# Attention over 4096 entities: numerator and row sums in two column halves of TensorE, walls added by Vector in pairs and by DMA

## The chip, the cores and the metric

The kernel runs on the 8 cores of one Trainium2 chip. Each core takes 512 of the 4096 rows; the cores exchange nothing. The metric is the device time of the slowest core in microseconds. The runs before the change have a median of 70.72 us.

## What is computed

One layer of graph attention, an ELU, a residual and a layer norm. With `x` (4096 x 64), 4096 entities of 64 features, and a 0/1 matrix `adj` (4096 x 4096):

```python
Wh, We = x @ W, entity_embs @ W
scores = (Wh @ a1)[:, None] + (We @ a2)[None, :]
e = where(scores > 0, scores, 0.2 * scores)
e = where(adj > 0, e, -9e15)
attention = softmax(e, axis=1)
x = layernorm(x + elu(attention @ entity_embs + x))
```

## The kernel before

Everything is transposed: entities lie on the 128 partitions and the core's 512 rows `i` in the free dimension. The 4096 entities are 32 tiles of 128. `adj` arrives by seven DMAs on the GpSimd queue (`LOADS`, tiles of 4, 4, 4, 4, 8, 4, 4), 128 KB per tile. `build_walls` (L336, Vector) turns a load into bf16 walls, 0 or 2^90.

The 32 tiles are cut into four groups of 4, 4, 8 and 16 (`GROUPS`). Each group has its own row of maxima, `m_row`, for the softmax; when a group ends, sums collected so far are rescaled. To find a group's maxima, TensorE counts levels (`count_levels` L669, a bf16 product with 128 weight columns and 512 moving columns per tile; `count_all` L658), Scalar makes `reached` (L531), TensorE makes `level_row` (L681 to L687), Scalar copies `low_row` (L538), and Vector makes `m_row` (L348). `max_columns` (L703, L705) then gives Scalar the factor `rescale` (L542).

Per tile the rest is a chain over four engines. `add_walls` gives `m_wall` = `m_row` + wall: even tiles on Vector (L356), odd tiles on GpSimd (L303), except that Vector adds two tiles at once at tiles 0 and 16 (`PAIRED`), and that tiles 22, 24, 26, 28, 30 are added by two accumulating DMAs on GpSimd's queue (L289). `make_z` (L369, Vector) makes `z`, in a ring of 6 buffers. Scalar takes the exponential, `prob` (L574, float32, 128 x 512). TensorE adds the tile to the group's sums: the weights are `ent` (128 entities x 65, the 65th column being ones, so that it gives the row sums), the moving operand is `prob`. The trace shows a float32 product as two passes, each with its own weight load (two records). Groups 0, 1 and 2 use the banks `numer[0]` and `numer[1]` in turn (`sums`, L714). Group 3 splits each tile in two halves of 256 columns (`half_sums`, L726), one in a `numer` bank and one in `absent`; for the last six tiles (`HALF_TILES`) all first halves come before all second halves, and `turn_last(0)` stands between them.

When a group is complete, Scalar copies its sums to `numer_sb` (`copy_sums`, L548, 65 x 512), TensorE turns them by four transposes (`turn_sums`, L750, in the order of slots `TURN_SLOT`), and Vector adds them to `acc` (`take_sums`, L386) after Scalar has scaled the old ones (`scale_sums`, L558). The last group is copied and turned in halves (`copy_last` L596, `turn_last` L738), and the closing part runs per half: Vector's `add_rows`, `norm_rows`, `scale_rows` (L408 to L442) with Scalar's `exp_rows` and `root_rows` between, then the DMA of `out`.

The order on every engine is written out by hand. TensorE's main loop goes over slots `t`; in a slot come `max_columns`, `count_levels`, `count_all`, `level_row`, then the sums of tile `t - 1` (`LAG` = 1), then `turn_sums`. Scalar's loop has `prob(t)` first in slot `t`, then whatever the slot tables name. Vector's loop goes in steps of two tiles: walls, `take_sums`, `add_walls(t + 2)`, `make_z(t + 1)`, `make_z(t + 2)`.

Of the kernel before, what the change touches and what calls it, by code (L numbers as in the profile page):

```python
# [36 lines left out]
COPY_SLOT = (6, 14, 20)  # L37
TURN_SLOT = (8, 15, 22)
# [8 lines left out]
HALF_TILES = 6  # L47
BY_DMA = ((22, 24, 26), (28, 30))
# [3 lines left out]
def gat_layernorm(nc, adj_t, x_t, x_rows, ent_rows, w_a, out):  # L52
# [24 lines left out]
    BY_DVE = [0] + list(range(2, TILES, 2))  # L77
    LATE = START[G - 1]
    PAIRED = (0, LATE)
    BY_POOL = [t for t in range(3, TILES, 2) if t - 1 not in PAIRED]  # L80
    DMA_OF = {t: k for k, tiles in enumerate(BY_DMA) for t in tiles}
    BY_DVE = [t for t in BY_DVE if t not in DMA_OF]
# [7 lines left out]
    with ExitStack() as ctx:  # L90
# [27 lines left out]
        numer_sb = sb("numer_sb", [FE, N_I], F32)  # L118

        ent = sb("ent", [P, TILES, FE], F32)  # L120
# [8 lines left out]
        ident = sb("ident", [P, P], F32)  # L129
        ident_bf = sb("ident_bf", [P, P], BF16)  # L130
# [49 lines left out]
        consts_made = sem("consts_made")  # L180
        x_less_made = sem("x_less_made")
# [39 lines left out]
        m_wall_by_pool = sem("m_wall_by_pool")  # L221
# [24 lines left out]
        y_out_made = sem("y_out_made")  # L246

# [20 lines left out]
        def _(pool):  # L268
# [22 lines left out]

            for t in BY_POOL:
                if t == LATE + 3:
                    pool.wait_ge(m_wall_by_dve, BY_DVE.index(LATE) + 1)
                    add_by_dma(0)
                if t == LATE + 7:
                    add_by_dma(1)
                if t - 1 in DMA_OF:
                    pool.wait_ge(z_made, t - YR + 1)
                else:  # L300
                    pool.wait_ge(m_wall_by_dve, BY_DVE.index(t - 1) + 1)
                pool.wait_ge(walls_made, LOAD_OF[t] + 1)
                nc.gpsimd.tensor_tensor(m_wall[:, t % YR, :], m_row[:, GROUP_OF[t] % 2, :], tile_of(wall, t),  # L303
                                        ALU.add).then_inc(m_wall_by_pool, 1)

        @block.vector
        def _(dve):
# [4 lines left out]
            nc.vector.memset(eps[:, :], EPS).then_inc(consts_made, 1)  # L312
            dve.wait_ge(ident_made, 1)
            nc.vector.tensor_copy(ident_bf[:, :], ident[:, :]).then_inc(ident_bf_made, 1)

# [35 lines left out]
            def add_walls(t):  # L351
                g = GROUP_OF[t]
                n = 2 if t in PAIRED else 1
# [6 lines left out]
            def make_z(t):  # L360
                if t >= ZR:
                    dve.wait_ge(prob_made, t - ZR + 1)
                if t in BY_POOL:
                    dve.wait_ge(m_wall_by_pool, BY_POOL.index(t) + 1)
                elif t in DMA_OF:
# [38 lines left out]
            def add_rows(n, bank):  # L404
# [3 lines left out]
                nc.vector.tensor_tensor(acc[:, part, :], bank[:, 0:CC * FE].rearrange("p (c f) -> p c f", f=FE),  # L408
# [105 lines left out]
            add_rows(1, lev)  # L514
# [5 lines left out]
        def _(act):  # L520
# [71 lines left out]
            def copy_last(n, bank):  # L592
                part = slice(n * CUT, (n + 1) * CUT)
                act.wait_ge(sums_made, G + n)
                act.wait_ge(sums_turned, G - 1)
                nc.scalar.copy(numer_sb[:, part], bank[0:FE, part]).then_inc(sums_copied, 1)  # L596
# [14 lines left out]
            copy_last(0, numer[(G - 1) % 2])  # L611
            exp_rows(0)
            copy_last(1, absent)
# [5 lines left out]
        def _(pe):  # L619
# [88 lines left out]

            def sums(t):
                g = GROUP_OF[t]  # L710
                if t == START[g] and g >= 2:
                    pe.wait_ge(sums_copied, g - 1)
                pe.wait_ge(prob_made, t + 1)
                mm = nc.tensor.matmul(numer[g % 2][0:FE, :], ent[:, t, :], prob[:, t, :],  # L714
                                      start=t == START[g], stop=t == START[g + 1] - 1)
                if t == START[g + 1] - 1:
                    mm.then_inc(sums_made, 1)

            def half_sums(t, n):
                if t == LATE:  # L720
                    pe.wait_ge(sums_copied, G - 2)
                    pe.wait_ge(reached_made, G)
                pe.wait_ge(prob_made, t + 1)
                bank = (numer[(G - 1) % 2], absent)[n]
                part = slice(n * CUT, (n + 1) * CUT)
                mm = nc.tensor.matmul(bank[0:FE, part], ent[:, t, :], prob[:, t, part], start=t == LATE, stop=t == TILES - 1)  # L726
                if t == TILES - 1:
                    mm.then_inc(sums_made, 1)

            def turn_last(n, bank):  # L730
                pe.wait_ge(sums_copied, G + n)
                if n == 0:
                    pe.wait_ge(acc_made, G - 2)
                else:
                    pe.wait_ge(rescale_made, G - 1)
                for c in range(CC):
                    at = n * CC + c
                    mm = nc.tensor.transpose(bank[:, c * FE:(c + 1) * FE], numer_sb[:, at * P:(at + 1) * P], ident[0:FE, 0:FE])  # L738
                mm.then_inc(last_turned, 1)

            def turn_sums(g):
                pe.wait_ge(sums_copied, g + 1)
# [22 lines left out]
            for t in range(TILES - HALF_TILES + LAG):  # L765
# [13 lines left out]
                if LAG <= t < LATE + LAG:  # L779
                    sums(t - LAG)  # L780
# [45 lines left out]
```

## Time and profile before

| | us |
|---|---|
| median of 3 runs | 70.72 (70.65 to 71.09) |
| the profiled execution | 70.44 |
| its span, slowest core | 68.4 (the cores: 66.7 to 68.4) |
| busy: TensorE products | 56.0 (82% of the span) |
| busy: Vector | 50.8 (74%) |
| busy: Scalar | 41.1 (60%) |
| busy: GpSimd | 23.3 (34%) |

All times in the rows are microseconds from the start of the span, unless marked ns. PE is TensorE's products, PEld its weight loads, DVE Vector, ACT Scalar, POOL GpSimd. The execution is longer than its span by some 2 us that lie around it. The busy time of TensorE is modelled: a product's record holds some 0.17 us of latency behind the streaming, so passes that follow one another overlap in the records, and their pitch is read from their starts.

### The profile page before, as it was taken

The numbers are of one execution on the slowest core, as the hardware profiler recorded it, in microseconds if no ns is written. First come the engines' busy times: TensorE is split into PE (matmuls) and PEld (weight loads), VectorE is DVE, ScalarE is ACT, GpSimd is POOL, SyncE is SP. The second block draws the span as 40 slices with busy tenths as digits, with TensorE's granted clock in tenths as the row PEclk, the third lists the DMA queues.
The fourth block names the chain that finished last, engine by engine and source line by source line (L and its number), as shares of the span: only waits on it lengthen the run. The fifth ranks groups of instructions, "written<-read, shape, count | busy, mean of one in ns | idle before, by whom it ended". The sixth has DMA issues, their size and how long they took to land.

```text
span 68.4 us, 932 instructions; the slowest of 8 cores (66.7 to 68.4 us)
## 1 busy us (share of the span) xinstructions
PE 56.0 (82%) x252; PEld 26.8 (39%) x254; DVE 50.8 (74%) x128; ACT 41.1 (60%) x104; POOL 23.3 (34%) x30
## 2 busy tenths in 40 slices
PE   2969999897989719899599999999999999991000
PEld 1247732232573113322246333355666663641000
DVE  3019796895959099979999948979775999268850
ACT  3400860974474608999986599529996799214220
POOL 5009930000006006606336600868999800000000
PEclk9999999999999999999999999999999999999955
DMA  0898899999999999899900000087180000000011
GB/s 0 184 253 178 155 101 163 139 163 151 175 180 177 192 153 192 141 187 180 189 7 0 0 0 0 0 126 104 23 131 10 0 0 0 0 0 0 0 43 38
DMA packets 2853, 6.38 MB, mean 93 GB/s; under 512 B 352, under 2 KB 1504, under 8 KB 2720
## 3 DMA queue, kind: packets, MB, share of 16 engines
q0 software_dynamic: 1680, 4.85, 45.4%
q1 hardware_dynamic: 1024, 1.21, 7.4%
q10 hardware_dynamic: 144, 0.27, 1.4%
q8 instruction: 2, 0.03, 0.2%
q14 instruction: 3, 0.02, 0.1%
HBM read 9.73 MB, written 0.13 MB: 144 GB/s over the span
## 4 chain that ended last, share of the span: by engine, by line
PE 40%; DMA 30%; DVE 9%; ACT 9%; issue 5%; POOL 3%; DVEq 0%; ACTq 0%
DMA adj<-adj_t 25%; PE numer L714 12%; PE numer L726 11%; PE absent L726 8%; PE absent L669 5%; DMA wa<-w_a 5%; ACT prob L574 4%; ACT thermo L525 3%; POOL adj L279 3%; PE turned L750 1%; DVE stats L430 1%; PE aux L633 1%; DVE z L369 1%; DVE m_row L348 1%; DVE h L415 1%
## 5 line engine op out<-in xcount | busy, mean ns | idle before, releaser
L303 POOL TENSOR_TENSOR m_wall<-m_row,wall 128x512 bf16<-128x512 bf16 x14 | 16.8, 1338 | 23.0 <-DVE m_wall L356 23.0
L574 ACT ACTIVATE prob<-z,s_bias 128x512 f32<-128x512 f32 x32 | 22.0, 717 | 4.3 <-DVE z L369 4.3
L369 DVE SCALAR_TENSOR_TENSOR z<-s1p,s_kink,m_wall 128x512 f32<-128x512 f32 x27 | 19.4, 747 | 1.1 <-POOL m_wall L303 0.9
L714 PE MATMUL numer<-prob,ent 128*65 128x512 f32 x32 | 15.6, 601 | 0.0
L726 PE MATMUL numer<-prob,ent 128*65 128x256 f32 x32 | 9.2, 383 | 0.0
L669 PE MATMUL absent<-wall,thermo 128*128 128x512 bf16 x31 | 7.9, 380 | 1.6 <-DVE wall L336 0.8
L726 PE MATMUL absent<-prob,ent 128*65 128x256 f32 x32 | 8.8, 379 | 0.0
L525 ACT ACTIVATE thermo<-steps_row,s_next 128x128 bf16<-128x128 bf16 x20 | 6.9, 391 | 2.3 <-DVE s_next L465 2.3
L336 DVE TENSOR_SCALAR wall<-adj 128x2048 bf16<-128x2048 bf16 (+1 forms) x7 | 5.4, 769 | 3.3 <-DMA adj<-adj_t 3.3
L622 PE MATMUL numer<-ones_bf 128*128 128x512 bf16 x14 | 5.9, 546 | 1.2 <-DVE eps L312 1.2
L714 PEld LDWEIGHTS numer<-prob,ent 128*65 128x65 f32 x32 | 3.9, 137 | 5.6 <-ACT prob L574 2.3
L627 PE MATMUL turned<-ent,ones 128*128 128x256 f32 x16 | 5.7, 507 | 0.0
L726 PEld LDWEIGHTS numer<-prob,ent 128*65 128x65 f32 x32 | 4.1, 137 | 3.5 <-ACT prob L574 1.2
L323 DVE TENSOR_TENSOR ent_wa<-ent,aux 128x640 f32<-128x640 f32 (+2 forms) x4 | 2.7, 680 | 3.6 <-PE aux L633 3.2
L356 DVE TENSOR_TENSOR m_wall<-m_row,wall 128x512 bf16<-128x512 bf16 (+1 forms) x11 | 5.2, 470 | 0.1
L726 PEld LDWEIGHTS absent<-prob,ent 128*65 128x65 f32 x32 | 4.3, 138 | 2.3
L563 ACT ACTIVATE ent_wa<-ent_wa 128x64 f32<-128x64 f32 x10 | 2.4, 243 | 4.7 <-DVE ent_wa L323 4.7
L279 POOL DMA_DIRECT2D adj<-adj_t x7 | 3.9, 584 | 3.6 <-PE aux L633 3.5
L669 PEld LDWEIGHTS absent<-wall,thermo 128*128 128x128 bf16 x32 | 2.7, 97 | 5.7 <-DVE wall L336 3.0
L627 PEld LDWEIGHTS turned<-ent,ones 128*128 128x128 f32 x16 | 4.2, 262 | 1.0
L531 ACT ACTIVATE reached<-absent,reach_col 128x512 bf16<-128x512 f32 x4 | 2.7, 682 | 2.5 <-PE absent L669 2.5
L348 DVE SCALAR_TENSOR_TENSOR m_row<-low_row,low_width,top 128x512 bf16<-128x512 f32 x4 | 3.0, 744 | 1.5 <-ACT low_row L538 1.0
(92 smaller groups left out, 57.8 us busy)
## 6 DMA issues: line engine op xcount, KB each, us to landing
adj<-adj_t POOLq DMA_DIRECT2D x6, 512.0 KB, 15.1
adj<-adj_t POOLq DMA_DIRECT2D x1, 1024.0 KB, 21.8
ent<-ent_rows SPq DMA_DIRECT2D x2, 325.0 KB, 4.9
wall<-m_row POOLq DMA_DIRECT2D x1, 384.0 KB, 4.7
ent<-ent_rows ACTq DMA_DIRECT2D x1, 260.0 KB, 3.2
wall<-m_row POOLq DMA_DIRECT2D x1, 256.0 KB, 3.8
ent<-ent_rows SPq DMA_DIRECT2D x1, 130.0 KB, 5.6
xt<-x_t SPq DMA_DIRECT2D x1, 128.0 KB, 5.5
```

The source lines that it names most:

```text
L279: pool.dma_start(tile_of(adj, LOAD_AT[v], LOADS[v]), tile_of(adj_t, LOAD_AT[v], LOADS[v])).then_inc(adj_loaded[v], 16)
L303: nc.gpsimd.tensor_tensor(m_wall[:, t % YR, :], m_row[:, GROUP_OF[t] % 2, :], tile_of(wall, t), ALU.add).then_inc(m_wall_by_pool, 1)
L336: nc.vector.tensor_scalar(tile_of(wall, LOAD_AT[v], LOADS[v]), tile_of(adj, LOAD_AT[v], LOADS[v]), 0.0, WALL, ALU.is_le, ALU.mult).then_in ...
L356: nc.vector.tensor_tensor(m_wall[:, t % YR:t % YR + n, :], m_row[:, g % 2, :].unsqueeze(1).to_broadcast([P, n, N_I]), tile_of(wall, t, n). ...
L369: nc.vector.scalar_tensor_tensor(out=z[:, t % ZR, :], in0=s1p[:, :], scalar=s2_kink[:, t:t + 1], in1=tile_of(wall, t) if t in DMA_OF else ...
L525: nc.scalar.activation(thermo[:, t, :], steps_row[:, :], ACT.Relu, bias=s2_next[:, t:t + 1], scale=-1.0).then_inc(thermo_by_act, 1)
L574: nc.scalar.activation(prob[:, t, :], z[:, t % ZR, :], ACT.Exp, bias=s2_bias[:, t:t + 1]).then_inc(prob_made, 1)
L622: nc.tensor.matmul(numer[1][:, :], ones_bf[:, :], ones_bf[:, :].unsqueeze(1).to_broadcast([P, N_I // P, P]), start=True, stop=True)
L627: nc.tensor.matmul(turned[:, 0:PER * F], ones[:, :], ent[:, n * PER:(n + 1) * PER, 0:F], start=n == 0, stop=n == NE - 1, skip_group_check= ...
L669: mm = nc.tensor.matmul(absent[:, :], thermo[:, n, :], tile_of(wall, n), start=n == 0, stop=n == START[g + 1] - 1, skip_group_check=True)
L714: mm = nc.tensor.matmul(numer[g % 2][0:FE, :], ent[:, t, :], prob[:, t, :], start=t == START[g], stop=t == START[g + 1] - 1)
L726: mm = nc.tensor.matmul(bank[0:FE, part], ent[:, t, :], prob[:, t, part], start=t == LATE, stop=t == TILES - 1)
```

## The change

It does five things.

- **Sums.** `sums` and `half_sums` become one function, `sum_alone`, for all tiles. `ent` has 64 columns (no ones). A tile is four float32 products of 256 moving columns: for each half `n` of the 512 rows, the numerator goes to one half of TensorE's weight columns (output partitions 0 to 63 or 64 to 127), and a product with `ones` as 64 weight columns, which gives the row sums, to the other. Even tiles have the numerator in the lower half, odd tiles in the upper. All groups put half `n` in bank `n` of `banks_of(g)`: `numer[0]` and `numer[1]` for groups 0 to 2, `absent` and `lev` for group 3.
- **Banks.** Groups 0 to 2 no longer alternate; `open_group(g)` makes TensorE wait before a group's first tile until the group before is copied (groups 1 and 2), or until `reached` and `rescale` of the last group are made (group 3).
- **Copies and folding.** A copy is two Scalar instructions of 128 x 512, one per bank. The transposes become `fold_chunk`: a product with 128 weight columns from `numer_sb` and `fold` (two identities side by side, added) as the moving operand, and a second with `share` (1/64) that gives one column of row sums. `COPY_SLOT` goes from (6, 14, 20) to (5, 9, 18) and `TURN_SLOT` from (8, 15, 22) to (6, 13, 20).
- **The end.** The last six tiles are no longer ordered by halves; `turn_last(0)` and `turn_last(1)` follow the last tile.
- **Walls.** Vector adds tiles 0 to 23 in twelve pairs, GpSimd adds none; tiles 24 to 31 are added by two DMAs of four tiles each, both issued once Vector has added tile 16.

```diff
-COPY_SLOT = (6, 14, 20)
-TURN_SLOT = (8, 15, 22)
+COPY_SLOT = (5, 9, 18)
+TURN_SLOT = (6, 13, 20)
...
-BY_DMA = ((22, 24, 26), (28, 30))
+BY_DMA = ((24, 25, 26, 27), (28, 29, 30, 31))
...
+        def banks_of(g):
+            return (absent, lev) if g == G - 1 else (numer[0], numer[1])
...
-            for t in BY_POOL:
...
+            pool.wait_ge(m_wall_by_dve, BY_DVE.index(LATE) + 1)
+            for n in range(len(BY_DMA)):
+                add_by_dma(n)
...
-                n = 2 if t in PAIRED else 1
+                n = 2
...
             def copy_sums(g):
-                act.wait_ge(sums_made, g + 1)
                 if g >= 1:
                     act.wait_ge(sums_turned, g)
-                nc.scalar.copy(numer_sb[:, :], numer[g % 2][0:FE, :]).then_inc(sums_copied, 1)
+                for n in range(2):
+                    act.wait_ge(sums_made, 2 * g + n + 1)
+                    nc.scalar.copy(numer_sb[:, n, :], banks_of(g)[n][:, :]).then_inc(sums_copied, 1)
...
+            def add_up(at, n, half, col, weights, moving):
+                g = GROUP_OF[at]
+                out = banks_of(g)[n][half * F:(half + 1) * F, col * CUT:(col + 1) * CUT]
...
+                return nc.tensor.matmul(out, weights, moving[:, n * CUT:(n + 1) * CUT], start=first, stop=False, skip_group_check=True)
...
+            def open_group(g):
+                if g == G - 1:
+                    pe.wait_ge(reached_made, G)
+                    pe.wait_ge(rescale_made, G - 1)
+                elif g >= 1:
+                    pe.wait_ge(sums_copied, 2 * g)
+
+            def sum_alone(t):
+                pe.wait_ge(prob_made, t + 1)
+                for n in range(2):
+                    if t % 2 == 0:
+                        numerator(t, n, 0)
+                        add_up(t, n, 1, 1, ones[:, 0:F], prob[:, t, :])
+                    else:
+                        add_up(t, n, 0, 1, ones[:, 0:F], prob[:, t, :])
+                        mm = numerator(t, n, 1)
+                        if t + 1 in START:
+                            mm.then_inc(sums_made, 1)
...
+            def fold_chunk(bank, c):
+                n = c // CC
+                at = c % CC * P
+                nc.tensor.matmul(bank[:, c * FE:c * FE + F], numer_sb[:, n, at:at + P], fold[:, :], start=True, stop=True)
+                return nc.tensor.matmul(bank[:, c * FE + F:(c + 1) * FE], numer_sb[:, n, CUT + at:CUT + at + P], share[:, :],
+                                        start=True, stop=True)
...
                 for c in range(CH):
-                    mm = nc.tensor.transpose(turned[:, c * FE:(c + 1) * FE], numer_sb[:, c * P:(c + 1) * P], ident[0:FE, 0:FE])
+                    mm = fold_chunk(turned, c)
...
-            for t in range(TILES - HALF_TILES, TILES):
-                half_sums(t, 0)
-            for t in range(TILES - HALF_TILES, TILES):
-                half_sums(t, 1)
-                if t == TILES - 4:
-                    turn_last(0, turned)
-            turn_last(1, lev)
+            turn_last(0, turned)
+            turn_last(1, top)
```

## Rows read from the trace of the kernel before

**Rows 1.** The chain that ended last: start, length, what.
```profile
31.99 1.14 DVE wall L336
...
33.18 1.90 PE absent L669 x8
...
35.94 0.25 PE turned L750 x4
...
40.95 4.35 PE numer L714 x10
...
55.28 0.43 PE absent L726 x2
...
57.48 0.65 PE numer L726 x2
...
60.08 0.14 PE turned L738 x2
60.24 0.30 DVE acc L408
```

**Rows 2.** Two stretches: length, busy time of each engine (instructions), clock, DMA.
```profile
30.20:41.20 11.00, 10.48 (x63) 4.27 (x63) 9.90 (x19) 9.49 (x24) 4.62 (x4) 1.00 0.35 64
41.20:57.40 16.20, 16.20 (x76) 8.76 (x74) 13.88 (x24) 13.11 (x26) 10.45 (x9) 1.00 0.28 41
```

**Rows 3.** Instructions of single lines: ns min/median/max, first and last start, forms.
```profile
L726 PE MATMUL numer<-prob,ent x8: 379/379/431, 56.4 to 58.4; 128*65 128x256 f32 x8
...
L750 PEld LDWEIGHTS turned<-ident,numer_sb x12: 140/142/145, 35.4 to 52.0; 65*128 65x128 f32 x12
...
L627 PEld LDWEIGHTS turned<-ent,ones x16: 190/190/332, 4.9 to 20.1; 128*128 128x128 f32 x16
```

**Rows 4.** Timeline of TensorE: start, length to the last end, line, operation, count.
```profile
13.85 1.04 PE L669 MATMUL absent<-wall,thermo 128*128 128x512 bf16 x4
...
14.82 0.29 PEld L756 LDWEIGHTS s1p<-xt,wa_col 64*128 64x128 f32 x2 [0.42 <-issue]
...
45.13 0.27 PEld L750 LDWEIGHTS turned<-ident,numer_sb 65*128 65x128 f32 x3 [0.29 <-issue]
...
45.47 0.09 PEld L703 LDWEIGHTS lev<-ones_bf,m_row 1*128 1x128 bf16 x1
...
57.48 0.19 PEld L726 LDWEIGHTS numer<-prob,ent 128*65 128x65 f32 x2 [0.47 <-ACT prob L574]
```

**Rows 5.** Timeline around the end of group 0.
```profile
28.43 2.99 PE L714 MATMUL numer<-prob,ent 128*65 128x512 f32 x6
...
29.59 0.71 ACT L574 ACTIVATE prob<-z,s_bias 128x512 f32<-128x512 f32 x1
...
31.39 0.57 ACT L548 COPY numer_sb<-numer 65x512 f32<-65x512 f32 x1
```

**Rows 6.** Groups by line and shape: busy us, mean ns, idle before.
```profile
L369 DVE SCALAR_TENSOR_TENSOR z<-s1p,s_kink,m_wall 128x512 f32<-128x512 f32 x27 | 19.3, 743 | 1.1 <-POOL m_wall L303 0.9
...
L356 DVE TENSOR_TENSOR m_wall<-m_row,wall 128x512 bf16<-128x512 bf16 x9 | 3.8, 417 | 0.1
...
L531 ACT ACTIVATE reached<-absent,reach_col 128x512 bf16<-128x512 f32 x4 | 2.7, 683 | 2.3 <-PE absent L669 2.2
...
L356 DVE TENSOR_TENSOR m_wall<-m_row,wall 128x1024 bf16<-128x1024 bf16 x2 | 1.4, 692 | 0.1
...
L558 ACT ACTIVATE scaled<-turned,rescale 128x65 f32<-128x65 f32 x4 | 0.9, 308 | 0.0
```

**Rows 7.** Timeline of the last passes and the last `y_out`.
```profile
60.04 1.46 PE L726 MATMUL absent<-prob,ent 128*65 128x256 f32 x6
...
66.09 0.29 DVE L442 TENSOR_TENSOR y_out<-centered,rstd 128x128 f32<-128x128 f32 x1 [0.40 <-ACT rstd L609]
```

**Rows 8.** DMA issues: size, microseconds from issue to landing.
```profile
wall<-m_row POOLq DMA_DIRECT2D x1, 384.0 KB, 4.7
...
wall<-m_row POOLq DMA_DIRECT2D x1, 256.0 KB, 3.8
```

More of the change, by code:

```diff
@@ L76, in gat_layernorm @@
     YR = 12
-    BY_DVE = [0] + list(range(2, TILES, 2))
     LATE = START[G - 1]
-    PAIRED = (0, LATE)
-    BY_POOL = [t for t in range(3, TILES, 2) if t - 1 not in PAIRED]
     DMA_OF = {t: k for k, tiles in enumerate(BY_DMA) for t in tiles}
-    BY_DVE = [t for t in BY_DVE if t not in DMA_OF]
+    BY_DVE = [t for t in range(0, TILES, 2) if t not in DMA_OF]
     assert all(t >= LATE + 4 for t in DMA_OF)
@@ L129, in gat_layernorm @@
         ident = sb("ident", [P, P], F32)
+        fold = sb("fold", [P, F], F32)
+        share = sb("share", [P, 1], F32)
         ident_bf = sb("ident_bf", [P, P], BF16)
@@ L312, in _ @@
             nc.vector.memset(eps[:, :], EPS).then_inc(consts_made, 1)
+            nc.vector.memset(share[:, :], 1.0 / F).then_inc(consts_made, 1)
             dve.wait_ge(ident_made, 1)
             nc.vector.tensor_copy(ident_bf[:, :], ident[:, :]).then_inc(ident_bf_made, 1)
+            nc.vector.tensor_tensor(fold[:, :], ident[:, 0:F], ident[:, F:2 * F], ALU.add).then_inc(fold_made, 1)
             def find_wa_col():
@@ L407, in add_rows @@
                 dve.wait_ge(evened, 1)
[L408 removed]
+                nc.vector.tensor_tensor(acc[:, part, :], bank[:, n * CC * FE:(n + 1) * CC * FE].rearrange("p (c f) -> p c f", f=FE),
                                         scaled[:, part, :], ALU.add).then_inc(last_made, 1)
@@ L513, in _ @@
             norm_rows(0)
-            add_rows(1, lev)
+            add_rows(1, top)
             scale_rows(0)
@@ L591, in _, with copy_last @@
                         lay_levels(LEVELS_BY_ACT[EARLY_BY_ACT + n])
-            def copy_last(n, bank):
-                part = slice(n * CUT, (n + 1) * CUT)
-                act.wait_ge(sums_made, G + n)
+            def copy_last(n):
+                act.wait_ge(sums_made, 2 * (G - 1) + n + 1)
                 act.wait_ge(sums_turned, G - 1)
-                nc.scalar.copy(numer_sb[:, part], bank[0:FE, part]).then_inc(sums_copied, 1)
+                nc.scalar.copy(numer_sb[:, n, :], banks_of(G - 1)[n][:, :]).then_inc(sums_copied, 1)
             def exp_rows(n):
@@ L707, in max_columns, with numerator @@
                 mm.then_inc(cols_mm, 1)
+            begun = set()
+            def add_up(at, n, half, col, weights, moving):
+                g = GROUP_OF[at]
+                out = banks_of(g)[n][half * F:(half + 1) * F, col * CUT:(col + 1) * CUT]
+                first = (g, n, half) not in begun
+                begun.add((g, n, half))
+                return nc.tensor.matmul(out, weights, moving[:, n * CUT:(n + 1) * CUT], start=first, stop=False, skip_group_check=True)
+            def numerator(t, n, half):
+                return add_up(t, n, half, 0, ent[:, t, :], prob[:, t, :])
@@ L709, in sums @@
             def sums(t):
                 g = GROUP_OF[t]
[L711 to L728, printed above, removed]
+                if t == START[g]:
+                    open_group(g)
@@ L734, in turn_last @@
                 else:
[L735 to L738, printed above, removed]
+                    pe.wait_ge(m_made, G)
+                for c in range(n * CC, (n + 1) * CC):
+                    mm = fold_chunk(bank, c)
                 mm.then_inc(last_turned, 1)
             def turn_sums(g):
-                pe.wait_ge(sums_copied, g + 1)
+                pe.wait_ge(sums_copied, 2 * (g + 1))
                 if g == 0:
                     pe.wait_ge(ent_sum_made, 1)
+                    pe.wait_ge(fold_made, 1)
+                    pe.wait_ge(consts_made, 6)
                 elif g == 1:
@@ L764, in _ @@
                 add_entities(n)
-            for t in range(TILES - HALF_TILES + LAG):
+            for t in range(TILES + LAG):
                 for g in range(1, G):
```

37 lines of the change are left out of this document (10 added, 27 removed).

## The prediction, made before the changed kernel was run

> **What bounds the kernel now.** I read the page first, then the chain of work that ended last, in order of time, then the stretches and the instructions of single engines. The page shows TensorE as the busiest engine; busy time alone proves nothing, so the chain has to say it. From 33.18 us to 60.08 us the chain stays on TensorE without a break [rows 1]. It is handed over by Vector's building of walls (1.14 us up to 33.14) and handed on to Vector's `add_rows(0)` at 60.24. In that stretch `sums` of one tile takes 0.86 us: ten passes, five tiles, in 4.35 us. A half tile, two passes of 256 columns, takes 0.43 us, so in halves a tile costs the same 0.86. The four turning passes of `turn_sums` take 0.25 us. In the stretches 30.20 to 41.20 and 41.20 to 57.40 TensorE is busy 10.48 of 11.00 and 16.20 of 16.20 us, Vector 9.90 and 13.88, Scalar 9.49 and 13.11, and TensorE's clock is granted in full [rows 2]. So whatever the change adds to TensorE's order after 33 us comes out at the end; what it adds to Vector has to pass some 2 to 3 us of room first. Near the end the stream waits for the last two `prob`: steps of 0.65 us instead of 0.43, twice, 0.44 us lost in all [rows 1].
>
> **The sums.** Before, a tile is one product with 65 weight columns: two passes of 512. After, it is four products with 64 weight columns and 256 moving columns, two passes each: eight passes. A pass of 256 costs 0.215 us (0.43 / 2). If a pass in one column half runs beside one in the other, the eight take four turns: 0.86 us, what it costs now. If they go one by one, it is 8 x 0.215 = 1.72 us. No row shows two passes at once, so these are the two ends. Between them lies a finer question. Where the stream started again after a wait, the first product was 0.052 us longer than the others (431 against 379 ns) and its two loads took 0.19 us together [rows 3, 4]: 0.05 us is a load of 65 columns that nothing covers. In a steady stream it is covered by the pass before. With the halves alternating, a product's first load may have to wait until the pass ahead has left the queue; then each product pays 0.052 us, four per tile, 0.21 us. I take 0.86 us: the tile's two products read different weight columns and write different partitions, and in every steady row of before the load is covered. So the best that this part can do, by the rows, is nothing gained.
>
> **Changes of shape.** Products with 64 weight columns now alternate with full ones (`count_levels`, `level_row`, the folding). Before, the change from full products (the last of four starts at 14.51, streaming 0.21 us to 14.72) to the 64-row product of L756 came with a first load at 14.82, 0.10 us after the array ran dry; and from turning passes (last load 45.26) to the one-row ones the next load is at 45.47, where their own pitch would have put it at 45.33 [rows 4]. So a change costs some 0.10 us and uncovers a load. I take 0.13 us, with 0 and 0.20 as ends. The Trainium skill ("TensorEngine Tiling (Array Packing)", Tiling Modes) says that changing the tiling mode, not merely the tile, drains TensorE. By that rule, the trace agrees at both places, and each boundary below is to be counted.
>
> **Folding.** `turn_sums` had four transposes, one pass each. `fold_chunk` has, for each of four chunks, two products whose weights are 128 columns of float32, each in two passes: 16 passes that stream only 64 columns or one, so the load is the price. Turning loads last 0.14 us each [rows 3] but follow one another at 0.065 (three from 45.13 on, the last at 45.26) [rows 4]; so a load's duration holds 0.08 us of latency. A plain float32 load of 128 columns lasts 0.19 us [rows 3], 0.11 without that latency. 16 x 0.11 = 1.76 us against 0.25, +1.5 us per `turn_sums`; the ends are 16 x 0.065 = 1.04 and 16 x 0.19 = 3.0. I take the middle, from the same kind of load.
>
> **The bank that is no longer alternated.** `open_group(1)` makes `sums(4)` wait until Scalar has copied both banks of group 0, since groups 0 to 2 now share `numer[0]` and `numer[1]`. Before, `sums(3)` to `sums(5)` ran from 28.43 without a pause (six passes in 2.99 us) [rows 5]. The copies stand behind `prob(5)` (29.59 + 0.71) on Scalar, and start some 0.3 us later because Vector's additions are longer (below), at 30.4. Each is 0.57 us, 0.5 in a row: 31.45. `sums(4)` waits from 29.3 until then. Behind it, in TensorE's order: `sums(4)` and `sums(5)` to 33.2; a change, 0.13; `turn_sums(0)`, 1.76, to 35.1; `max_columns`, 0.3; `sums(6)`, 0.86; a change: `count_levels` of the load of eight starts at 36.4 instead of 33.18, +3.2 us.
>
> **On to `sums(10)`.** From there the order is the old one less the old `turn_sums(0)` (-0.25) and with seven changes of shape (+0.9). One wait is new: Scalar's copies of group 1 stand in slot 9 and need `sums(7)`, done at 39.3, so `prob(10)` to `prob(12)`, `scale_sums(1)` (0.9 us) and `find_reached(3)` (0.68) [rows 6] queue behind them: 39.5 + 1.05 + 3 x 0.65 + 0.9 = 43.4, plus 0.68: 44.1, where TensorE would have come at 43.8. +0.3. `sums(10)` therefore starts some 4.35 us later than 40.95 (3.2 - 0.25 + 0.9 + 0.3, with 0.2 for the first loads after the changes).
>
> **On to the last sum.** Two foldings, 2 x 1.5 = 3.0; four changes, 0.5; the two waits for `prob` are gone since TensorE is now far behind Scalar, -0.44, and `turn_last(0)` no longer stands in the stream, -0.14. The last pass of before started at 61.12 (60.04 + 1.46 - 0.38) and streamed to 61.33 [rows 7]. After: 61.33 + 4.35 + 3.0 + 0.5 - 0.6 = 68.6, half 0 being complete two turns, 0.43 us, before it: 68.15.
>
> **The tail.** Before, half 0 was complete at 58.6 while half 1 still ran, and that lead is lost; it is in the sum above. From 68.15: 0.2 until Scalar sees it, 0.57 for the copy, 512 columns wide [rows 5], 0.1, eight folding passes at 0.11 = 0.88, 0.2 to land: `add_rows(0)` at 70.1 against 60.24, +9.85. From there Vector's list of before took 6.14 us to the last `y_out` (60.24 to 66.38) [rows 1, 7]. The second copy stands behind `exp_rows(0)` on Scalar, and copy and folding are 0.2 and 0.65 us longer, of which I put 0.5 under Vector's own work: +0.35, an estimate. In all +10.2 us.
>
> **What is hidden.** Vector adds twelve pairs at 0.69 instead of two pairs and nine singles at 0.42 [rows 6]: +3.1 us, of which only some 0.3 us reaches the start of the copies above; the rest lies under TensorE, which is over 7 us behind Vector at the end (without that cover it would be paid in full). GpSimd's 14 additions go; all that Vector waited for them was 0.9 us [rows 6]. The DMA additions are 1 MB instead of 640 KB. 384 KB took 4.7 us from issue to landing, 256 KB 3.8 [rows 8], so 512 KB should take 5.6 and both some 10 us from about 46.5: 57, while TensorE comes to tile 28 at about 65. `share` and `fold` are made in Vector's idle time before the first load of entities is there.
>
> **Sum.** The profiled execution took 70.44 us (span 68.4; the median of the runs, 70.72, is 0.3 above it). 70.44 + 10.2 = **80.6 us**.
>
> **Rivals.** (a) *Halves at once, but each product's first load uncovered.* +0.21 us per tile for the 28 tiles from `sums(4)` on: +5.9, 86.5 us. [...] Against: no load was uncovered in a steady row. The Trainium skill ("TensorE: Matmul & The Clock Gate", Measured speedup vs the span model) has three column tiles at 2.38 times one. As an estimate from that page, 2.38/3 of the ideal makes a tile 0.86 / 0.79 = 1.08 us, which would give 86.8 us; no run here shows it yet. (b) *One by one.* +0.86 for 28 tiles, 24.1: 104.7 us. For it: nothing in this trace ever ran side by side. (c) *A float32 pass in a column half streams at twice the rate*, 0.43 us a tile. TensorE then leaves the path, but the copies, `turn_sums(0)` and the counting still push `m_row` of group 3 back by 2.3 us, to 43.5; from there Vector needs three more pairs, two `take_sums` and 16 `z` at 0.66, to 58.3; `prob`, sums, copy and folding give 61.3 against 60.24: 71.9 us, and 70.7 with the folding at its low end, no change that can be told. It decides once a tile costs under some 0.5 us. Against: passes of 256 and 512 columns cost in proportion, so the columns set the price. (d) *Cheap folding, free changes of shape*: three foldings at 1.04, half of one in the tail, and eleven or more changes at nothing, -4.1: 76.5.
>
> **Chances.** Forecast 0.45, (a) 0.30, (b) 0.15, (c) 0.06, (d) 0.04. The range 76.5 to 87 holds the forecast, (a) and (d), 0.79. A measurement of this kernel tells about 1% from no change; faster by more than that 0.03, within it 0.03 (both from the low end of (c)), slower 0.94.
>
> **What would show it.** After: passes of 256 columns in pairs with nearly one start, 0.86 us a tile (1.08 for (a), 1.72 for (b), 0.43 for (c)); a pause of TensorE before `sums(4)` of some 2 us, ended by Scalar's copy; `turn_sums` 1.5 to 2 us; about 0.1 us at each change of shape; Vector with long waits for TensorE at `take_sums`; `add_rows(0)` near 70. The forecast is wrong above all if the pitch of a tile isn't 0.86.

## The result, and the profile after

The changed kernel takes 82.41 us (82.05 to 82.76, 4 runs), the one before 70.75 us beside it: ratio 1.164, 95% interval 1.157 to 1.170. It is 11.7 us slower; 80.6 us was forecast, 9.9 us more. The profiled execution took 82.76 us with a span of 79.9 us. Some executions of a kernel are slowed by a lower clock on the cores of one die, and all medians, here and below, leave those out.

The chain of the kernel after that ended last, on its slowest core (start, length, what), answers to [rows 1]:

```profile
25.19 0.04 DVE wall L329
...
31.90 0.96 ACT numer_sb L540 x2
...
32.91 1.95 PE numer L707 x16
34.86 0.36 PE turned L740 x2
35.22 0.17 PE turned L741 x2
...
37.01 1.01 PE numer L707 x8
38.03 1.83 PE absent L660 x8
...
40.88 0.97 PE absent L660 x4
...
46.05 2.74 PE numer L707 x24
48.80 0.37 PE turned L740 x2
...
50.67 1.88 PE numer L707 x16
...
69.30 0.59 ACT numer_sb L587
...
77.58 0.29 DVE y_out L433
```

From 32.91 to 69.28 us the chain is on TensorE alone. L740 and L741 are the two products of `fold_chunk`. A tile has eight passes (`x8`): 1.01 us where it follows another shape, some 0.86 us more for each tile behind it (1.88 for two, 2.74 for three). Three places carry most of the loss. `sums(4)` starts at 32.91 when Scalar's copies end. A `turn_sums` takes 1.87 us (48.80 to 50.67) instead of 0.25. And the first half of the rows is closed only after the last tile.

TensorE's timeline around tile 4 shows the wait and how the passes lie:

```profile
32.91 0.13 PEld L707 LDWEIGHTS numer<-prob,ent 128*64 128x64 f32 x1 [2.15 <-ACT numer_sb L540]
32.91 0.43 PE L707 MATMUL numer<-prob,ent 128*64 128x256 f32 x1 [1.70 <-ACT numer_sb L540]
...
32.92 0.43 PE L707 MATMUL numer<-prob,ones 128*64 128x256 f32 x1
...
33.18 0.38 PE L707 MATMUL numer<-prob,ent 128*64 128x256 f32 x1
```

The numerator and the row sums start within 0.01 us of each other, in both halves of the array, and the next pair follows 0.27 us later, from then on every 0.215. Only the first product after a wait or a change of shape is longer (0.43 against 0.38), which I read as the uncovered load.

The two profiled executions' last `y_out` ends at 66.38 and 77.87; the table below shows where the 11.5 us between them arose. Its first point is Vector's start on the walls of the fourth load (tiles 12 to 15), and its last pass is that of the last tile's second half, taken to the end of its streaming, as in the prediction (start 69.30 and 0.215):

```profile
23.85 0.04 DVE wall L336
...
36.19 0.86 PE absent L669 x4
```

```profile
69.30 0.38 PE L707 MATMUL lev<-prob,ent 128*64 128x256 f32 x1
```

(the first two from the chain of the kernel before, the third from TensorE's timeline after)

| stretch, up to | before | after | lost |
|---|---|---|---|
| the fourth load's walls | 23.85 | 25.19 | 1.3 |
| `count_levels` of the load of eight | 33.18 | 38.03 | 3.5 |
| `sums(10)` | 40.95 | 46.05 | 0.3 |
| the end of the last pass | 61.33 | 69.51 | 3.1 |
| the last `y_out` | 66.38 | 77.87 | 3.3 |

What lies ahead of the fourth load's walls differs from core to core: they begin at 22.15 to 23.86 us on the eight cores before, at 22.05 to 25.52 after, and at 22.84 to 24.60 in a second profiled execution of the changed kernel (`again`). From there to the last `y_out`, which I call the main stretch, the cores agree: 42.53 to 42.57 us before, 52.31 to 53.15 after, in both executions. So the change costs 9.8 us in the main stretch where TensorE keeps its clock to the end, and up to 10.6 where it loses it in the closing. The experiments below are compared by this stretch too, since neither the start nor what lies around the span enters it.

### The profile page after: what moved, and what is told of

Read it like the earlier page. It is cut to its first block, busy times and chain, and to the rows that moved or that the text cites. A ratio compares the mean times of both kernels' runs of the same rounds, so it can differ in the third digit from the quotient of the medians.

```text
span 79.8 us, 1330 instructions; the slowest of 8 cores (76.4 to 79.9 us)
## 1 busy us (share of the span) xinstructions
PE 63.5 (80%) x462; PEld 37.6 (47%) x462; DVE 53.9 (68%) x131; ACT 43.1 (54%) x107; POOL 7.5 (9%) x16
## 4 chain that ended last, share of the span: by engine, by line
PE 48%; DMA 29%; DVE 7%; ACT 7%; issue 4%; POOL 1%; SPq 1%; DVEq 0%; ACTq 0%
DMA adj<-adj_t 21%; PE numer L707 15%; PE absent L707 9%; PE lev L707 8%; DMA ent<-ent_rows 8%; PE turned L740 5%; PE absent L660 5%; PE turned L741 3%; ACT prob L566 2%; ACT numer_sb L587 1%; POOL adj L280 1%; ACT thermo L516 1%; ACT numer_sb L540 1%; PE top L740 1%; DVE m_wall L349 1%
## 5 line engine op out<-in xcount | busy, mean ns | idle before, releaser
L707 PE MATMUL numer<-prob,ent 128*64 128x256 f32 x64 | 16.4, 389 | 1.7 <-ACT numer_sb L540 1.7
L707 PE MATMUL numer<-prob,ones 128*64 128x256 f32 x64 | 16.3, 389 | 0.0
L707 PEld LDWEIGHTS numer<-prob,ent 128*64 128x64 f32 x64 | 7.8, 136 | 4.5 <-ACT numer_sb L540 2.1
L707 PE MATMUL absent<-prob,ent 128*64 128x256 f32 x32 | 9.6, 381 | 0.0
L707 PE MATMUL absent<-prob,ones 128*64 128x256 f32 x32 | 9.6, 381 | 0.0
L707 PE MATMUL lev<-prob,ent 128*64 128x256 f32 x32 | 9.5, 379 | 0.0
L707 PE MATMUL lev<-prob,ones 128*64 128x256 f32 x32 | 9.5, 379 | 0.0
L707 PEld LDWEIGHTS numer<-prob,ones 128*64 128x64 f32 x64 | 7.8, 136 | 3.2 <-issue 1.3
L349 DVE TENSOR_TENSOR m_wall<-m_row,wall 128x1024 bf16<-128x1024 bf16 x12 | 8.2, 687 | 0.1
L740 PE MATMUL turned<-fold,numer_sb 128*128 128x64 f32 x28 | 5.9, 292 | 0.3 <-ACT numer_sb L587 0.3
```

The lines of the kernel that those rows point to most:

```text
L349: nc.vector.tensor_tensor(m_wall[:, t % YR:t % YR + n, :], m_row[:, g % 2, :].unsqueeze(1).to_broadcast([P, n, N_I]), tile_of(wall, t, n). ...
L707: return nc.tensor.matmul(out, weights, moving[:, n * CUT:(n + 1) * CUT], start=first, stop=False, skip_group_check=True)
L740: nc.tensor.matmul(bank[:, c * FE:c * FE + F], numer_sb[:, n, at:at + P], fold[:, :], start=True, stop=True)
```

## The experiments

All times are medians, and the ratio is to the kernel before, run beside them. "Main stretch" is the lowest and highest of the eight cores, in the profiled execution. The changed kernel itself was run again beside others:

| kernel | us | ratio (95%) | main stretch |
|---|---|---|---|
| `again`: the changed kernel, unedited | 81.61 | 1.151 (1.146 to 1.156) | 52.31 to 53.15 |
| `not_in_turn` | 82.32 | 1.166 (1.151 to 1.181) | 53.15 to 53.99 |
| `one_half` | 90.00 | 1.275 (1.263 to 1.287) | 61.01 to 61.48 |
| `fold_twice` | 92.39 (one run) | 1.31 (no interval) | 62.18 to 64.18 |
| `one_transpose` | 78.53 | 1.111 (1.103 to 1.119) | 49.75 to 50.26 |
| `copy_early` | 80.52 | 1.141 (1.132 to 1.151) | 51.46 to 52.54 |
| `halves_last` | 80.08 | 1.132 (1.127 to 1.138) | 50.90 to 51.47 |
| `walls_only` (on the kernel before) | 71.78 | 1.012 (1.008 to 1.017) | 43.47 to 43.51 |
| `walls_back` | 82.65 | 1.168 (1.160 to 1.176) | 52.42 to 53.23 |
| `ent65` | 81.19 | 1.150 (1.137 to 1.164) | 52.32 to 53.13 |
| `pairs` | 78.61 (two runs) | 1.11 (no interval) | 49.76 to 50.66 |
| `combo` | 81.11 | 1.148 (1.140 to 1.157) | 50.36 to 53.80 |

> The changed kernel itself, unedited, so that the three kernels beside it can be compared with it on one chip. 82.4 us.

It is the unedited kernel with which the others are compared below: 81.61 us, ratio 1.151, where the first measurement gave 1.164. The main stretch is the same in both, and the walls of the fourth load begin at 24.60 us on the latest core here, at 25.52 there: the 0.8 us between the two medians go with the start. Differences of 1% in the medians of kernels that weren't run side by side are therefore not read; the main stretch decides.

**Both products in one half.**

```diff
                     if t % 2 == 0:
                         numerator(t, n, 0)
-                        add_up(t, n, 1, 1, ones[:, 0:F], prob[:, t, :])
+                        add_up(t, n, 0, 1, ones[:, 0:F], prob[:, t, :])
                     else:
-                        add_up(t, n, 0, 1, ones[:, 0:F], prob[:, t, :])
+                        add_up(t, n, 1, 1, ones[:, 0:F], prob[:, t, :])
```

> The changed kernel, but a tile's numerators and its row sums go to the same column half (even tiles the lower, odd tiles the upper), so that the two products of a pair cannot run side by side. Theory (passes in different halves run side by side, passes in one half one after the other, in program order): a tile takes 8 x 0.215 = 1.72 us instead of 0.86, some 28 tiles on the path, so 82.4 + 24 = 106 us. Rival (the queue looks ahead, so that a tile in one half runs beside the next tile in the other): 0.86 us a tile where tiles follow one another, and a time near 82.4 to 90 us.

90.0 us: not the 106 of the theory, and the upper end of the rival's 82.4 to 90. The chain of this kernel and TensorE's timeline say why:

```profile
41.50 1.87 PE numer L707 x8
...
50.26 3.71 PE numer L707 x24
```

```profile
66.27 0.65 PE L707 MATMUL absent<-prob,ent 128*64 128x256 f32 x2
66.76 0.59 PE L707 MATMUL absent<-prob,ones 128*64 128x256 f32 x2
67.19 0.38 PE L707 MATMUL lev<-prob,ent 128*64 128x256 f32 x1
67.19 0.43 PE L707 MATMUL absent<-prob,ones 128*64 128x256 f32 x1
```

A tile that stands alone takes 1.87 us: its passes run one after the other. Where tiles follow one another each further one costs 0.92 us ((3.71 - 1.87) / 2). The timeline shows how: tile 20, in the lower half, starts at 66.27, and the first product of tile 21 (`absent<-prob,ones`, the line at 67.19 with 0.43), in the upper half, starts beside tile 20's third product. So (b) of the rivals holds inside a half and nowhere else. The next tile doesn't start beside the first product of the one ahead: it starts half a tile behind it, ahead of one product that stands before it in the program. Nine times on TensorE's path a tile follows another shape; at 0.86 us each that is an estimated 7.7 us, most of the 8.7 us (52.31 to 61.01) by which the main stretch grew, and 0.06 us for every further tile is the rest.

**Not in turn.**

```diff
                 for n in range(2):
                     if t % 2 == 0:
                         numerator(t, n, 0)
-                        add_up(t, n, 1, 1, ones[:, 0:F], prob[:, t, :])
...
+                for n in range(2):
+                    if t % 2 == 0:
+                        add_up(t, n, 1, 1, ones[:, 0:F], prob[:, t, :])
```

(and the same for odd tiles)

> The changed kernel, but within a tile both products of one column half stand before both of the other (in the order of the program A A B B instead of A B A B). Theory in the form that passes start in program order, at most one step ahead: only the last pass of one half overlaps the first of the other, so a tile takes six turns of 0.215 us or more, 1.3 us, and the kernel 82.4 + 28 x 0.43 = 94 us. Rival (each half has its own queue, several products deep): 0.86 us a tile and 82.4 us as before.

82.32 us; a tile at 1.3 us, and with it the 94 us, is ruled out. In its timeline a tile whose two numerators stand first in the program still starts both halves at once:

```profile
59.35 0.43 PE L707 MATMUL absent<-prob,ent 128*64 128x256 f32 x1
59.37 0.43 PE L707 MATMUL absent<-prob,ones 128*64 128x256 f32 x1
```

The first version of the theory, that passes start in program order, falls with both runs. What stays is that each column half takes its own products in order, and that a product may start ahead of one that stands before it in the program and belongs to the other half. Neither run shows it ahead of more than one; whether that is a limit of TensorE or comes from the wait for `prob` between two tiles isn't known. The order isn't quite free either: the main stretch is 0.84 us longer than in the changed kernel (53.15 against 52.31). About half of that lies at the end: the chain of this run has the last half tile (0.45 us) still ahead of the first copy. The rest is spread over the tiles.

**Folding twice.**

```diff
+                nc.tensor.matmul(bank[:, c * FE + F:(c + 1) * FE], numer_sb[:, n, CUT + at:CUT + at + P], share[:, :], ...)
+                nc.tensor.matmul(bank[:, c * FE:c * FE + F], numer_sb[:, n, at:at + P], fold[:, :], start=True, stop=True)
```

> The changed kernel with the folding of every chunk done twice. Theory (TensorE's order is the path, the folding is paid in full): the three foldings of 1.87 us and the two half foldings of the end come again, 3 x 1.8 + 0.8 + 0.7, 82.4 + 6.9 = 89.3 us. Rival (part of it lies under waits): below 87 us.

92.39 us, 3.1 us more than the sum. The chain and the stretches of this kernel (length, busy time of each engine, clock) show a second price:

```profile
38.50 1.91 PE numer L707 x8
40.41 2.50 PE absent L660 x8
...
55.05 0.28 PE turned L743 x2
55.50 3.51 PE numer L707 x16
```

```profile
51.80:55.40 3.60, 3.60 (x34) 3.60 (x32) 1.81 (x4) 0.89 (x2) 1.91 (x2) 1.00 0.79 113
55.40:63.70 8.30, 8.30 (x66) 4.78 (x66) 5.67 (x9) 4.37 (x11) 0.00 (x0) 0.80 0.55 79
```

During the doubled folding (3.6 us of passes that stream 64 columns or one) the clock is granted in full, TensorE is busy throughout, and behind it the clock falls. The two tiles after it took 3.51 us instead of 1.88, half the clock. The same happened behind the folding of group 0: a tile took 1.91 us instead of 1.01, the counting of eight 2.50 instead of 1.83. Together that is 3.2 us on this core, about what the sum lacks. Every core of this run shows one or two such falls, behind the first or the second doubled folding or in its last passes; one core has a fall at 26 us as well, before any folding. In the changed kernel, where a folding is half as long, the clock stays full from 24 to 68 us on all eight cores, in both profiled executions.

**One transpose instead of the numerators' folding.**

```diff
-                nc.tensor.matmul(bank[:, c * FE:c * FE + F], numer_sb[:, n, at:at + P], fold[:, :], start=True, stop=True)
+                nc.tensor.transpose(bank[:, c * FE:c * FE + P], numer_sb[:, n, at:at + P], ident[:, :])
```

This kernel leaves out the addition of the upper half (the numerators of the odd tiles); it is run for its time alone.

> The changed kernel with the numerators turned by one transpose of 128 weight columns per chunk instead of folded; this leaves out the addition of the upper half (the numerators of the odd tiles of a group), the row sums are folded as before. It undoes half of the folding: of sixteen passes in turn_sums eight stay and four transposes come. Theory (TensorE's order is the path, the folding is paid by its passes): the product that goes takes 0.28 us per chunk, a transpose 0.065, so 12 x 0.2 for the three foldings and about 2 x 2 x 0.2 at the end: 81.6 - 3.2 = 78.4 us (1.106 times the kernel before). Rival (the folding's price is its waits and changes of shape): no more than 1 us gained.

78.53 us against 81.61, and 78.4 expected; the main stretch is 2.6 to 2.9 us shorter. In its chain a chunk costs 0.17 + 0.12 us where it was 0.28 + 0.17:

```profile
47.65 0.12 PE turned L741 x2
47.77 0.17 PE turned L740
```

A `turn_sums` is 1.24 us instead of 1.87, three times, 1.9 us, and the closing has four cheaper chunks. Each transpose took 0.17 us, more than the 0.065 I put for it, and the row sums' product less than before, so the sum of 78.4 came out by two misses that offset each other. The folding is paid by its passes; by this run the numerators' part of it is nearly 3 us of the loss.

**The copies of group 0 earlier.**

```diff
-COPY_SLOT = (5, 9, 18)
+COPY_SLOT = (4, 9, 18)
```

> The changed kernel with the copies of group 0 one slot earlier on Scalar, COPY_SLOT = (4, 9, 18): behind prob(4) instead of prob(5). TensorE waits 1.7 us for them ahead of tile 4. Theory (the shared banks put Scalar's copies on the path): the copies end some 0.6 us earlier, limited by the end of tile 3's sums, and the kernel gains 0.5 us, 81.1 us beside 81.6 for the unedited one. Rival (the wait is caught up behind it): no change.

80.52 us, ratio 1.141 against 1.151 of the unedited one: 0.7 us by the ratios, with intervals that overlap. The traces show the gain. Here is the way from the fourth load's walls to `sums(4)`, on the slowest core of `again` and then on a core (5) of this run:

```profile
24.21 0.04 DVE wall L329
...
31.93 1.95 PE numer L707 x16
```

```profile
24.77 0.04 DVE wall L329
...
30.57 0.98 ACT numer_sb L540 x2
...
31.60 1.99 PE numer L707 x16
```

7.72 us against 6.83. On seven of the eight cores of this run it is 6.82 or 6.83, in the unedited kernel 7.72 to 7.74 on all, and the 0.9 us are kept: the main stretch is 0.85 us shorter, 51.46 against 52.31 where the clock holds. So the theory's direction holds, and the gain is larger than the 0.5 expected. The eighth core had the lower clock from 26 to 29 us, before the copies, and took 7.90 us; it was the slowest of this run and hides most of the gain in its time. What remains is 0.8 us of waiting for the copies, where it was 1.7.

**The last six tiles by halves.**

```diff
+HALF_TILES = 6
...
-            for t in range(TILES + LAG):
+            for t in range(TILES - HALF_TILES + LAG):
...
+            for t in range(TILES - HALF_TILES, TILES):
+                sum_alone(t, [0])
+            for t in range(TILES - HALF_TILES, TILES):
+                sum_alone(t, [1])
+                if t == TILES - 4:
+                    turn_last(0, turned)
-            turn_last(0, turned)
             turn_last(1, top)
```

> The changed kernel with the order of the kernel before for the last six tiles: all first halves of the rows, then all second halves, with the first half folded and closed meanwhile. Theory (the lead of the first half was lost, and the second half then pays for a late copy behind the first half's exponential): the closing of the first half begins some 2 us earlier, the second half's copy no longer waits, 82.4 - 2.2 = 80.2 us. Rival (the end is set by the second half's sums alone): 82.4 us or more, for two changes of shape and the folding in the stream add 1.1 us.

80.08 us, 1.5 us less than the unedited one (ratios 1.132 and 1.151), where 2.2 was expected. The main stretch is 1.4 us shorter where the clock holds (50.90 against 52.31), and 2.2 against the cores of the unedited kernel that lose it in the closing (53.15). So the lost lead of the first half was part of the loss. The size was off; the chain shows the folding of the first half in the stream and the changes of shape around it:

```profile
66.66 1.29 PE lev L708 x12
67.95 0.37 PE turned L741 x2
...
68.94 1.47 PE lev L708 x12
```

**The walls alone, and the walls taken back.** `walls_only` is the kernel before with `BY_DMA`, `BY_DVE`, `add_walls`, `make_z` and GpSimd's list as in the change. `walls_back` is the reverse edit on the changed kernel.

> The kernel before with only the walls changed: twelve pairs on Vector, none on GpSimd, tiles 24 to 31 by DMA. TensorE is the bound there with little room (0.5 us ahead of 33 us, 0.4 us at the end). Theory: between no change and +1.1 us (0.3 us of each of Vector's four longer additions before the last load's walls), 70.6 to 71.8 us. Rival (GpSimd's additions held Vector or TensorE up): faster than before by over 0.5 us.

71.78 us, +1.2% (0.8 to 1.7). The main stretch is 43.47 to 43.51 us on the eight cores, 0.95 more than before. On the slowest core, whose fourth walls begin at 24.30:

```profile
34.16 1.90 PE absent L653 x8
...
61.26 0.31 DVE acc L392
```

The load of eight is counted 9.86 us behind the fourth walls, before 9.33 [rows 1]: 0.5 us, and nothing of it is caught up until `add_rows(0)`. The other 0.4 us lie in the closing, where Vector's list takes 6.51 us instead of 6.14: ahead of `y` of the second half it stands still for 0.41 us without waiting for anything that the profile shows. That wasn't expected, and its cause is open.

> The changed kernel with the walls as before: GpSimd adds the odd tiles, Vector single tiles, the DMAs 384 and 256 KB. Theory (the walls are off the path but for some 0.3 us of Vector's pairs ahead of the copies of group 0): 82.1 us, at most 0.5 us below the unedited one. Rival (Vector's pairs or the larger DMAs are part of the loss): 2 us or more below it.

82.65 us, 1.0 us above the unedited one, the other way than expected. From the fourth load's walls (24.69) to `sums(4)` (32.14) the slowest core took 7.45 us:

```profile
24.69 0.04 DVE wall L342
...
32.14 1.95 PE numer L722 x16
```

Against 7.72 in the unedited kernel the new walls therefore cost 0.27 us there, as forecast; seven cores show it. But the closing took 0.4 us longer, by the same unexplained pause of Vector ahead of `y`, and the main stretch came out no shorter (52.42 to 53.23). So the new walls carry some 0.3 us of the loss, ahead of the copies, and taking them back gains nothing at the end. The rest of the 1.0 us between the medians isn't in the main stretch, and its cause is open.

**Entities with 65 columns.**

```diff
-        ent = sb("ent", [P, TILES, F], F32)
+        ent = sb("ent", [P, TILES, FE], F32)
...
-                return add_up(t, n, half, 0, ent[:, t, :], prob[:, t, :])
+                return add_up(t, n, half, 0, ent[:, t, 0:F], prob[:, t, :])
```

> The changed kernel with the entities stored and loaded with 65 columns as before (the 65th is not used). The changed kernel begins its main part 0.8 to 1.3 us later than the one before: the first small load, of the weights, lands later on all cores. Theory (the shape of the entity loads, rows of 8192 instead of 8320 bytes, delays what shares the DMA engines with them): the start comes back, 82.4 - 0.8 = 81.6 us. Rival (it is something else, or chance): 82.4 us and TensorE's first wait for the weights as long as in the changed kernel.

81.19 us, ratio 1.150, beside 1.151 for the unedited kernel, and the same main stretch. In the profiled run GpSimd waited 2.9 to 3.8 us for the product of the weights on the eight cores; in the unedited kernel 3.8 to 4.6 in the first profiled run, but 3.5 to 5.0 in the second, and 3.0 to 3.6 in the kernel before. These overlap. On the slowest core the start was late by 1.3 us in one profiled execution of the changed kernel and by 0.4 in the other, and whether the shape of the loads does it isn't settled.

**The halves used for two tiles.**

```diff
+                if t - t % 2 in TWINS:
+                    if t % 2:
+                        for n in range(2):
+                            numerator(t - 1, n, 0)
+                            numerator(t, n, 1)
+                        row_sums()
+                        waiting.append(t - 1)
...
+                nc.gpsimd.tensor_tensor(twin[:, k % 4, :], prob[:, t, :], prob[:, t + 1, :], ALU.add).then_inc(twin_made, 1)
```

`row_sums` adds up `ones` times the summed tile of the pair before, one half of the rows in each column half.

> The changed kernel with the column halves used for two tiles: in each pair of tiles but a group's last, the numerator of the even tile runs beside that of the odd one, GpSimd adds the two prob tiles, and one product with ones per half of the rows gives the row sums of both; the product for one half of the rows runs beside that for the other. A pair takes 0.86 + 0.43 us of TensorE instead of 1.72. Theory (side by side is real, TensorE is the path): 11 such pairs on the path, 11 x 0.43 = 4.7 us less, 76.9 us. Rival (GpSimd's float32 additions or the later start of a pair take the place of it): above 79 us.

78.61 us: 3.0 us less than the unedited kernel, 2.5 by the main stretch, where 4.7 was expected. The pairs themselves cost what the theory says, 1.30 us (59.42 to 60.72). But the chain now leaves TensorE twice, for Scalar:

```profile
40.38 0.59 ACT numer_sb L552
...
43.50 0.73 ACT reached L534
...
51.30 0.86 ACT prob L578 x2
...
52.88 0.60 ACT numer_sb L552
...
59.42 0.43 PE lev L719 x4
...
60.72 0.43 PE lev L719 x4
```

With TensorE faster, Scalar's list, with the copies of groups 1 and 2 in the midst of its `prob`, is the next bound. GpSimd's additions (1.3 to 2.1 us) aren't on the chain. Six of the eight cores also had the lower clock for a while between 24 and 32 us, where the unedited kernel had none.

> The pairs (but for the last six tiles), the order by halves for the last six tiles, the early copies and the 65-column entities together. By the single runs and terms: 81.6 - 9 x 0.43 - 1.3 - 0.5 - 0.8 = 75.1 us. The foldings, three of 1.87 us and two halves, stay, so it should not come down to the 70.9 us of the kernel before.

81.11 us, slower than `pairs` and `halves_last` alone. The chain and the stretches of the slowest core:

```profile
37.09 1.91 PE numer L720 x8
39.00 3.53 PE absent L673 x8
```

```profile
36.10:39.00 2.90, 2.90 (x22) 1.74 (x22) 2.90 (x5) 1.70 (x5) 1.18 (x1) 0.52 0.00 0
39.00:42.60 3.60, 3.60 (x10) 1.11 (x12) 2.83 (x4) 0.00 (x0) 0.36 (x1) 0.50 0.00 0
```

From the last chunk of group 0's folding (36.4 us) on, this core had half the clock for 6 us, so that a tile and the counting of eight took 5.4 us instead of 2.8. All eight cores of that run show one or two falls to the lower level. On five cores one begins between 24 and 28 us, before any folding; such falls are in `pairs` alone too, on six cores. On five cores one begins 1 to 1.7 us after the start of group 0's folding; such a fall is in none of the four edits run alone. The four weren't run in pairs, so more can't be said. Nor is the clock the whole reason: on the three cores without the second kind the main stretch is 50.4 to 50.6 us, no shorter than in `pairs`. No version came near the 70.9 us of the kernel before.

## Why the prediction was right, and where it missed

The direction, the mechanism of the sums and the size were right. Step by step, with the start's 1.3 us taken off what was measured:

| later than before, at | forecast | measured |
|---|---|---|
| `count_levels` of the load of eight | 3.2 | 3.5 |
| `sums(10)` | 4.35 | 3.8 |
| the end of the last pass | 7.3 | 6.8 |
| `add_rows(0)` | 9.85 | 9.5 |
| the last `y_out` | 10.2 | 10.2 |

That the last row agrees so well is partly luck: single steps missed by 0.2 to 0.9 us in both directions, and the misses offset each other.

- **The bound.** TensorE is the path from group 0 on, in both kernels. Extra passes were paid nearly in full (`one_transpose`), more than in full once the clock fell (`fold_twice`).
- **The sums, 0.86 us.** Measured 0.86, so nothing gained and nothing lost, as the forecast had it against rivals (a), (b) and (c). `one_half` shows what (b) would have looked like: 1.87 us for a tile alone. The reason I gave (loads covered, both halves free) fits; I had not seen that a product can start ahead of one that stands before it.
- **Changes of shape.** Forecast 0.13 us each. A tile alone takes 1.01 instead of 0.86, four counting passes 0.97 (40.88) instead of 0.86 (36.19 before): 0.15 and 0.11. The Trainium skill ("TensorEngine Tiling (Array Packing)", Tiling Modes) says that changing the tiling mode drains TensorE; by these two lengths, the trace agrees, though they don't tell a drain from an uncovered load.
- **Missed: from the counting to `sums(10)`.** I added 1.15 us there, measured were 0.25 (7.77 us before, 8.02 after). The wait for Scalar (0.3) didn't come: the chain stays on TensorE. And the seven changes came to some 0.5 us instead of 1.1, since the old order already paid something at the same places (0.91 for one of its tiles, 1.90 for eight counting passes).
- **Folding.** Forecast 1.76 us per `turn_sums`, measured 1.87.
- **The bank.** `sums(4)` waited 2.15 us (forecast 29.3 to 31.45), and `count_levels` of the load of eight came 3.5 us late, beyond the start's 1.3 us (forecast 3.2).
- **Up to the last pass.** The last pass ended at 69.51, with the start's 1.3 us taken off 68.2; forecast 68.6.
- **Missed: the start.** The forecast had nothing there. In the profiled execution the chain begins 1.3 us later on the slowest core, behind a longer wait for the weights. With the 0.3 us by which the median before lies above the execution that I added to, this is most of the 1.8 us between 80.6 and 82.4. Its cause is open, and in the second profiled execution it was 0.4.
- **Missed: the clock in the closing.** I put 0.35 us for the second half's copy and folding. Where TensorE keeps its clock that is what it is: Vector's list from the first `add_rows` to the last `y_out` took 6.47 or 6.48 us on four cores, before 6.14. On the slowest core it took 6.84, and up to 7.30 on others. TensorE had stood still for 1.9 us, then the folding of the second half ran at a granted clock of 0.67 (72.90 to 74.40):

```profile
72.90:74.40 1.50, 1.43 (x8) 1.34 (x8) 0.81 (x6) 0.50 (x2) 0.00 (x0) 0.67 0.00 0
```

  The stretch after it, 74.4 to 77.9, is at 0.50. Before, TensorE had only two short transposes in the closing. With the main stretch of all cores, the clock there costs up to 0.8 us (53.15 - 52.31).
- **The walls.** I let 0.3 us of Vector's longer additions reach the path. In the changed kernel that is what they cost ahead of the copies (0.27, `walls_back`). On the kernel before they cost 0.95 us (`walls_only`), 0.4 of it in the closing, where the cause is open. The two DMAs took 7.0 us each in the median, not 5.6, and Vector didn't wait for them.

## What to carry to other kernels

Two products in different column halves do run side by side in float32, but here that bought nothing: a 65th weight column had cost nothing (a pass of 256 columns takes 0.215 us with 65 weight columns and with 64), and half of the array was spent on it. It paid where the second half did work of its own (`pairs`). What the new layout needs around it (a bank that can't alternate, a folding of sixteen loads for four transposes, changes of shape) is what to add up first. An order that gives half of the rows a head start was worth 1.4 us here. When a bound is relieved, look at who holds the next list. And compare two traces from a fixed event onwards: where the clock held, the distance from the fourth load's walls to the end agreed among the cores of a kernel to 0.05 us, while the medians moved by 0.8 us with the start.

## What the runs showed of the hardware that was not expected

- A product in one column half can start ahead of one in the other that stands before it in the program. With A A B B, both halves start at once (59.35 and 59.37); with whole tiles in turn, the next tile starts half a tile behind the one ahead (67.19 against 66.27), and a further tile costs 0.92 us where one alone takes 1.87. More than one product ahead was not seen.
- TensorE can be busy without a break and still lose its clock. Behind 3.6 us of passes that load 128 columns and stream 64 or one it fell from 2.4 to 1.2 GHz: 0.80 over the 8.3 us that followed (`fold_twice`). Foldings of 1.87 us left it at 1.00 in the changed kernel, three times on all eight cores; in `combo` it fell within the first of them on five cores, and was 0.50 from 39.0 to 42.6 us on the slowest.
- GpSimd adds two float32 tiles of 128 x 512 in 1.3 to 2.1 us (`pairs`), bf16 in 1.15 to 1.6 (before).
